# One stage for the sorting, the shared expert and the routed tiles of a decoder layer, with adding transfers in place of a store and a gather

## The edit

One stage, batches six and two, and tiles added in memory.

`assign`, both `shared_half` and `experts` become one stage, `feed_forward`. The sorting opens it; TensorE begins the first shared batch under it. Six shared batches come next, while GpSimd scatters the map; their results go back to x2 in memory. Then come the 72 tiles. A tile is no longer stored to `ys`: GpSimd adds its 128 rows to the rows of x2 in memory, by an indirect transfer with `compute_op=ALU.add`. Each such transfer is issued after the one before it has landed. Empty slots of the map point to spare rows behind x2, one for each slot, and are read from one spare row of xn. Then come the last two shared batches; their rows of x2 are read after all tiles are added. The six finished batches are copied from x2 to the output, memory to memory.

```diff
+EARLY = 6
...
-        zeros = s.sb("zeros", [P, ROUTED * MAPW])
+        blank = s.sb("blank", [P, ROUTED, MAPW])
+        spare = s.sb("spare", [P, ROUTED], I32)
...
+                nc.gpsimd.iota(spare[:], pattern=[[1, ROUTED]], base=B * S, channel_multiplier=ROUTED).then_inc(spare_done, 1)
...
+                nc.gpsimd.tensor_copy(blank[:, :, 0], spare[:]).then_inc(blank_done, 1)
...
+def feed_forward(nc, k, scratch, out):
...
+                load(0)
+                load(1)
+                for n in range(NR):
+                    load_res(n)
+                load(2)
+                for n in range(EARLY):
+                    if 3 + n <= EARLY:
+                        load(3 + n)
+                    store(n, scratch["x2"])
+                    if n + NR < EARLY:
+                        load_res(n + NR)
+                sp.wait_ge(mapped, 16 * 2 * TB)
+                sp.dma_start(mraw[:].rearrange("i p c -> i (p c)"), scratch["map"].rearrange("(i p) c -> i (p c)", p=P)
+                             ).then_inc(map_in, 16)
+                sp.wait_ge(xgturned, ROUTED)
+                if EARLY + 1 < B:
+                    load(EARLY + 1)
+                sp.wait_ge(added, 16 * ROUTED)
+                for n in range(EARLY, min(EARLY + NR, B)):
+                    load_res(n)
+                for n in range(EARLY):
+                    sp.dma_start(rows(orow, n), rows(scratch["x2"], n)).then_inc(passed_on, 16)
...
+                pool.wait_ge(ready, 1)
+                for t in range(TB):
+                    for n in range(2):
+                        pool.indirect_dma_start(scratch["map"], bass.IndirectOffsetOnAxis(
+                            ap=k["slots"][:, n, t:t + 1], axis=0), k["pay"][:, n, t], None).then_inc(mapped, 16)
+
+                pool.wait_ge(tok_done, 2)
+                pool.wait_ge(turned, EARLY + 1)
+                for i in range(NR):
+                    pool.wait_ge(r_out[i], 16 * len(range(i, EARLY, NR)))
+                for i in range(ROUTED + ADD):
+                    if i < ROUTED:
+                        if i >= R:
+                            pool.wait_ge(xgturned, i - R + 1)
+                        pool.indirect_dma_start(xg[:, i % R], None, scratch["xn"],
+                                                bass.IndirectOffsetOnAxis(ap=row[:, i:i + 1], axis=0)
+                                                ).then_inc(xg_in[i % R], 16)
+                    m = i - ADD
+                    if m >= 0:
+
+                        pool.wait_ge(ysb_done, m + 1)
+                        if m > 0:
+                            pool.wait_ge(added, 16 * m)
+                        pool.indirect_dma_start(scratch["x2"], bass.IndirectOffsetOnAxis(ap=tok[:, m:m + 1], axis=0),
+                                                ysb[:, m % R], None, compute_op=ALU.add).then_inc(added, 16)
+                pool.wait_ge(added, 16 * ROUTED)
...
+                turn(0)
+                batches(0, EARLY, min(EARLY + 1, B))
...
+                groups(pe, tile, mybir.EngineType.PE)
...
+                    batches(EARLY, B, B)
...
                     if down:
 
                         jj, qq, i = down
                         e = es[q]
-                        wait_if(dve, y_out[qq], 16 * jj)
-                        dve.wait_ge(y_done, i + 1)
+                        if not isinstance(i, int) or i >= R:
+                            dve.wait_ge(added, 16 * (i - R + 1))
+                        dve.wait_ge(ey_done, i + 1)
...
+                rank()
+                dve.sem_inc(ready, 1)
+                batches(0, EARLY)
...
+        "x2": dram("scratch_x2", [B * S + ROUTED * P, D]),
+        "xn": dram("scratch_xn", [B * S + 1, D]),
...
-        "ys": dram("scratch_ys", [ROUTED * P, D]),
```

More of the change, by code:

```diff
@@ L1547, in experts_of @@
         skip_runtime_bounds_check_because="assign clamps each to 0..NE-1")[1]
-def assign(nc, k):
+def feed_forward(nc, k, scratch, out):
+    ALPHA, LIMIT = 1.702, 7.0
     GATE_STEPS = 20
-    with ExitStack() as c:
[L1557 to L1575, removed]
-        with nc.Block() as block:
@@ new lines, in feed_forward, with rows, flat, back @@
+    TB = B * TT
+    R = 4
+    UP, GATE, DOWN, ADD = 1, 2, 4, 9
+    GROUPS = ROUTED // R
+    NR = 2
+    with ExitStack() as c:
+        s = Scope(nc, c, "ff")
+        xT = s.sb("xT", [P, 2, DK, S])
+        res = s.sb("res", [P, NR, TT, D])
+        xin = s.sb("xin", [P, TT, D])
+        t1, sg = s.sb("t1", [P, S]), s.sb("sg", [P, S])
+        tp, hp, yp = s.ps("tp", [P, DK, S]), s.ps("hp", [P, 2, 2, S]), s.ps("yp", [P, 2, S])
+        xtp, atp = tp[:, 0], tp[:, 1]
+        pre, tot = yp[:, 0], yp[:, 1]
+        made, tri_done, counted, step, pay_0, g_step, exp_done, ready = (s.sem(n) for n in (
+            "made", "tri_done", "counted", "step", "pay_0", "g_step", "exp_done", "ready"))
+        res_in, r_out = ([s.sem(f"{n}{i}") for i in range(NR)] for n in ("res_in", "r_out"))
+        (x_in, turned, xT_done, h1_done, h3_done, t1_done, hh_done, g_done, sg_done, l_done, gs_done, a_done, y_done,
+         res_done, mapped, passed_on) = (s.sem(n) for n in (
+            "x_in", "turned", "xT_done", "h1_done", "h3_done", "t1_done", "hh_done", "g_done", "sg_done", "l_done",
+            "gs_done", "a_done", "y_done", "res_done", "mapped", "passed_on"))
+        xg_in = [s.sem(f"xg_in{i}") for i in range(R)]
+        (xgturned, xgT_done, cwc_done, eh_done, et_done, ehh_done, eg_done, esg_done, egs_done, el_done, ea_done,
+         aturned, aT_done, ey_done, ysb_done, added, map_in, map_turned, tok_done, cwT_done) = (s.sem(n) for n in (
+            "xgturned", "xgT_done", "cwc_done", "eh_done", "et_done", "ehh_done", "eg_done", "esg_done", "egs_done",
+            "el_done", "ea_done", "aturned", "aT_done", "ey_done", "ysb_done", "added", "map_in", "map_turned",
+            "tok_done", "cwT_done"))
+        def rows(a_, b):
+            return a_[b * S:(b + 1) * S].rearrange("(t p) f -> p t f", p=P)
+        def flat(a_):
+            return a_.rearrange("p t d -> p (t d)")
+        orow = out.rearrange("b s d -> (b s) d")
+        def back(j, q, n):
+            jj, qq = j + (q - n) // R, (q - n) % R
+            if isinstance(j, int) and not 0 <= jj < GROUPS:
+                return None
+            return jj, qq, jj * R + qq
+        def groups(eng, tile, engine):
+            def group(j):
+                es = experts_of(nc, engine, k, j) if engine is not None else None
+                for q in range(R):
+                    tile(j, q, es)
+            group(0)
+            group(1)
+            with eng.Fori(2, GROUPS) as j:
+                group(j)
+            group(GROUPS)
+        def wait_if(eng, sem, value):
+            if not isinstance(value, int) or value > 0:
+                eng.wait_ge(sem, value)
+        with ExitStack() as c2:
+            z = Scope(nc, c2, "as")
+            tri, ones = z.sb("tri", [P, P]), z.sb("ones", [P, P])
+            iota_i = z.sb("iota_i", [P, ROUTED], I32)
+            token_i = z.sb("token_i", [P, TB], I32)
+            iota, starts = z.sb("iota", [P, ROUTED]), z.sb("starts", [P, TB])
+            ca, cb = z.sb("ca", [P, NE, 2 * TB]), z.sb("cb", [P, NE, 2 * TB])
+            more, ntiles = z.sb("more", [P, NE, TB]), z.sb("ntiles", [P, NE])
+            na, nb = z.sb("na", [P, 2 * NE]), z.sb("nb", [P, 2 * NE])
+            base, slot, slotm, hit, hitw = (z.sb(n, [P, TB, NE]) for n in ("base", "slot", "slotm", "hit", "hitw"))
+            two, total = z.sb("two", [P, 2, TB]), z.sb("total", [P, TB])
+            ended, ef = z.sb("ended", [P, ROUTED, NE]), z.sb("ef", [P, ROUTED + 8])
+            sel, cw, top, expg, shift, score, biased, above, s2_, s4_, pick = (
+                z.sb(n, [P, TB, NE]) for n in ("sel", "cw", "top", "expg", "shift", "score", "biased", "above", "s2", "s4", "pick"))
+            c0, c1, c2_ = (z.sb(n, [P, TB, 2 * NE]) for n in ("c0", "c1", "c2"))
+            gmax, gsum, ginv, nabove = (z.sb(n, [P, TB]) for n in ("gmax", "gsum", "ginv", "nabove"))
+        hh, g, l, gs, t3 = (s.sb(n, [P, S]) for n in ("hh", "g", "l", "gs", "t3"))
+        a = s.sb("a", [P, 2, MF, S])
+        xgT = s.sb("xgT", [P, R, DK, P])
+        ysb = s.sb("ysb", [P, R, D])
+        cwc = s.sb("cwc", [P, R])
+        mraw = s.sb("mraw", [ROUTED, P, MAPW])
+        tok, row, cwT = s.sb("tok", [P, ROUTED], U32), s.sb("row", [P, ROUTED], U32), s.sb("cwT", [P, ROUTED])
+        xg = xin
+        g2, sg2, l2 = (y[:].rearrange("p (n f) -> p n f", n=2) for y in (g, sg, l))
+        ar = a[:, 0].rearrange("p m (r f) -> p (m r) f", f=FF)
+        aT = a[:, 1].rearrange("p m (r x s) -> p (m r) x s", x=MF, s=P)
+        with nc.Block() as block:
+            @block.sync
+            def _(sp):
+                def load(n):
+                    if n > 0:
+                        sp.wait_ge(turned, n)
+                    sp.dma_start(xin[:], rows(scratch["xn"], n)).then_inc(x_in, 16)
```

(219 more changed lines are left out.)

463 lines of the change are left out of this document (88 added, 375 removed).

## What the kernel has to compute

```python
logits = xt @ gate_w.T
scores = softmax(logits)
idx = top_k(scores + gate_b, 2)[1]
weights = take_along_axis(scores, idx)
cw = sum(one_hot(idx, 8) * weights[..., None], axis=1)
h1 = einsum('td,efd->etf', xt, w1) + b1[:, None, :]
h3 = einsum('td,efd->etf', xt, w3) + b3[:, None, :]
a = swiglu(h1 * h3)
y = einsum('etf,edf->etd', a, w2) + b2[:, None, :]
routed = einsum('te,etd->td', cw, y)
sh = swiglu((xt @ sw1.T + sb1) * (xt @ sw3.T + sb3))
x = x + routed + (sh @ sw2.T + sb2)
```

## Where the time went without the edit

| | |
|---|---|
| time before, median of 3 runs | 1951.55 us (1947.88 to 1952.68) |
| the profiled execution: its own time | 1943.34 us |
| the profiled execution: its span | 1941.7 us |
| mean granted TensorE clock | 0.946 of full speed |
| PE busy | 1686.3 us (87%) |
| DVE busy | 1362.5 us (70%) |
| ACT busy | 1032.3 us (53%) |
| POOL busy | 541.6 us (28%) |

### One profiled run, no edit

How to read it: one execution, slowest core, us unless ns; L and a number is a source line. 1 busy time by engine, 2 the same in 40 slices (tenths; PEclk the granted TensorE clock), 3 DMA queues, 4 the chain that set the end, 5 groups by cost and what they waited for, 6 DMA issues and landing times. The chain is left out here.

```text
span 1941.7 us, 39504 instructions
## 1 busy us (share of the span) xinstructions
PE 1686.3 (87%) x10124; PEld 1020.5 (53%) x10125; DVE 1362.5 (70%) x3897; ACT 1032.3 (53%) x2065; POOL 541.6 (28%) x700
## 2 busy tenths in 40 slices
PE   5883899999889959999999999687396999999896
PEld 3551455555456636556555656476153555555543
DVE  3774777777447759889998999443552878887745
ACT  1332566666545559999999999343221222222221
POOL 0113122222235302213321330254274211211076
PEclk9995899999989979999999999898597999999999
DMA  4997455555377642443434243477121111111174
GB/s 133 265 286 205 86 111 109 103 99 106 42 235 239 219 133 56 97 99 66 99 99 99 65 100 78 126 255 234 45 72 56 51 58 54 54 57 56 41 242 148
DMA packets 361341, 231.79 MB, mean 119 GB/s; under 512 B 220260, under 2 KB 335340, under 8 KB 361196
## 3 DMA queue, kind: packets, MB, share of 16 engines
q1 hardware_dynamic: 339892, 162.22, 32.3%
q0 software_dynamic: 21376, 68.70, 12.2%
HBM read 150.69 MB, written 79.76 MB: 119 GB/s over the span
## 5 line engine op out<-in xcount | busy, mean ns | idle before, releaser
L703 DVE CUSTOM_DVE_ANT_0 xa_neg<-xa_sc,kx_bias 128x512 f32<-128x512 f32 x512 | 337.5, 687 | 59.9 <-PE xa_sc L658 50.3
L750 ACT ACTIVATE xa_prob<-xa_neg,xa_nmax 128x512 f32<-128x512 f32 x512 | 352.3, 722 | 25.1 <-DVE xa_nmax L703 22.5
L668 PE MATMUL xa_ptp<-k_ident,xa_prob 128*128 128x128 f32 x2048 | 313.5, 275 | 2.8 <-ACT xa_prob L750 1.7
L1027 DVE CUSTOM_DVE_ANT_0 sa_neg<-sa_sc,kf_causal 128x128 f32<-128x128 f32 (+3 forms) x512 | 232.3, 489 | 85.1 <-PE sa_sc L949 75.9
L668 PEld LDWEIGHTS xa_ptp<-k_ident,xa_prob 128*128 128x128 f32 x2048 | 250.6, 142 | 64.9 <-issue 20.2
L2065 PE MATMUL ex_hp<-xk_w,ex_xgT 128*128 x576 | 261.3, 597 | 0.0
L1062 ACT ACTIVATE sa_pT<-sa_ring 128x512 f32<-128x512 f32 (+3 forms) x512 | 201.1, 444 | 103.0 <-PE sa_ring L988 94.3
L658 PE MATMUL xa_sc<-xa_ks,xa_qs 96*128 96x512 bf16 x512 | 198.0, 387 | 26.5 <-DMA xa_ks<-scratch_parts 26.4
L736 ACT COPY xa_pT<-xa_ptp 128x512 f32<-128x512 f32 x320 | 183.2, 573 | 0.0
L949 PE MATMUL sa_sc<-sa_ks,sa_qs 96*128 96x128 bf16 (+3 forms) x512 | 154.5, 314 | 19.8 <-DMA sa_ks<-scratch_parts 18.1
L2065 PEld LDWEIGHTS ex_hp<-xk_w,ex_xgT 128*128 128x128 f32 x576 | 104.8, 192 | 104.6 <-issue 104.6
(11 more groups left out here) (244 smaller groups left out, 2907.4 us busy)
## 6 DMA issues: line engine op xcount, KB each, us to landing
scratch_qkv<-ps_qkv SPq DMA_DIRECT2D x32, 384.0 KB, 3.1
scratch_parts<-ps_parts POOLq DMA_DIRECT2D x32, 384.0 KB, 3.8
scratch_parts<-pc_parts POOLq DMA_DIRECT2D x32, 384.0 KB, 2.7
scratch_ys<-ex_ysb SPq DMA_DIRECT2D x72, 128.0 KB, 1.7
ps_src<-scratch_qkv SPq DMA_DIRECT2D x64, 128.0 KB, 4.3
kx_mask<-in_mask_Bx1xSxS_ik_dram SPq DMA_DIRECT2D x8, 1024.0 KB
rt_raw<-in_L_ffn_w_dram SPq DMA_DIRECT2D x16, 512.0 KB
sa_qs<-scratch_parts SPq DMA_DIRECT2D x32, 192.0 KB, 2.9
```

The lines of the kernel that those rows point to most:

```text
L668: last = nc.tensor.transpose(ptp[:, i % NPT, kt * P:(kt + 1) * P], prob[:, i % NP_, kt * P:(kt + 1) * P], k["ident"][:])
L703: nc.vector.tensor_tensor_reduce(out=neg[:, j % NA], in0=sc[:, bank_of(j)], in1=bias[:, t], scale=-1.0, scalar=HUGE, op0=ALU.add, op1=ALU. ...
L750: nc.scalar.activation(prob[:, j % NP_], neg[:, j % NA], ACT.Exp, bias=nmax[:, j % NM:j % NM + 1], scale=-1.0).then_inc(prob_done, 1)
L1027: nc.vector.tensor_tensor_reduce(out=neg[:, j % NSC, 0:W], in0=sc[:, j % NSC, 0:W], in1=k["causal"][:, t, 0:W], scale=-1.0, scalar=HUGE, o ...
```

## On the chip

Change in run time: -1.7%.

The kernel takes 1918.3 us (median of 4, 1916.3 to 1925.0), beside 1952.1 us before in the same comparison: ratio 0.9832, 95% interval 0.9806 to 0.9859, 1.7% faster. The span of the profiled execution is 1917.2 us, only 24.5 less than the 1941.7 of the one before: its sorting begins 12.2 us later, as the stage ahead of it began 5.3 us later and took 6.8 us more in this execution.

What follows compares the result with a forecast made beforehand. TensorE and GpSimd's indirect transfers were taken to set the time. The feed-forward terms summed to 542 us for 578, a gain of 36, of which 32 was kept: 1920 us, range 1902 to 1980.

Steps and rivals of the forecast that it cites:

- The sum: Feed-forward part: sorting 28, batches 111, store and first gather 8, tiles 350, two batches 39, end 6: 542 us for 578.
- store and first gather: Between the early batches and the tiles: last store and first gather take 8 us.
- for a drain or slower start: Whole change: of the gain of 36 us, 32 were kept, to allow for a drain or slower start.
- Removes the gathers and sums, which put GpSimd on the chain: Last stage: its 64 gathers and VectorE's sums go, which put GpSimd on the chain; no separate size given.
- Removes three stage borders; two units run under the sorting: Feed-forward part: three stage borders go; two units of the first batch run under the sorting, saving some 5 us.
- Two batches move to the front: Two shared batches leave the last stage for the front; at TensorE's 19.4 us each, six take 116 us, less some 5.
- The map's scatters and its load hide under the batches: Early batches: the map's scatters and its load hide under the six shared batches; no separate size given.
- The doubt: the adding transfer as a floor of the tile: Tiles: landing of 3.5 to 4.5 us plus about 0.3 is a floor; landing after 5.3 would mean about 1988 us.
- Just hidden: Tiles: the adding transfer's estimated landing of 3.5 to 4.5 us just hides under a tile of 4.58 us.

## Looking back

### Why the prediction came out right, and where its steps were off

**Main cause.** The change made the kernel 1.7% faster (1952.1 to 1918.3 us) because TensorE stands idle less in the feed-forward part: 41.8 us instead of 74.8, while the same 1606 products keep it busy for about 500 us. The part shrank from 577.4 to 540.8 us. The idle time went at four places: 8.3 us in the sorting, 4.9 in the early batches, 4.5 in the wait for the map (row numbers and weights by slot, which the tiles need), 15.4 in the last batches.

**The sum.** The prediction put down sorting 28, six batches 111, store and first gather 8, tiles 350, two batches 39 and the end 6: 542 us. Measured: 29.8, 109.7, 7.7, 349.6, and 44.0 for the last two terms. Every term held within 2 us, and 1920 was forecast for 1918.3. A sum by stretches carried here, since TensorE's work was moved whole from one stretch to another. That 1920 came this near is in part luck. The sum gave 36 us, of which 4 were kept in hand "for a drain or slower start". The feed-forward part showed no such loss (36.7 us saved), and about as much was lost ahead of it, as told at the end.

**"Removes the gathers and sums, which put GpSimd on the chain".** True of the chain, small in price. With the 64 gathers and the sums left out of the kernel before, and nothing else changed, 6 to 7 us went, 7.2 of them in the last stage, though the gathers and the issue time around them were 53% of that stage's chain. TensorE's four batches lay right behind.

**"Removes three stage borders; two units run under the sorting".** A border is the barrier of all engines between two stages; the units are the first products of the shared batches. This is worth more. With the sorting run alone again, the stretch up to the last early batch grew by 7.1 us, where the prediction had credited 5. With the rows of the last two batches loaded, and those of the seventh turned, only after the tiles, as a border does it, the last stretch grew by 9.6 us, of which 2.4 came back in the early batches. These runs' whole times (0.9873 and 0.9867 of before) are not clear of the change's 0.9832 (0.9806 to 0.9859), but they differ from it by the size that the traces show: some 8 and 7 us, with feed-forward parts 8.3 and 6.9 us longer. Gathers, sorting and this border come to some 21 us of the 36.7 if they add up, which no run shows. The border between the early batches and the tiles was not tried by itself, nor was the faster clock (3.7 us less for the same products); what they are worth is left open.

**"Two batches move to the front".** The prediction moved them at TensorE's price, and with six and two that held. It is not a law: split four and four, the changed kernel took 0.9922 of before, and its feed-forward part 20.9 us more. The 64 scatters of the map then outlast the batches (the wait for the map grew from 7.7 to 18.0 us), a load of rows is issued behind the copies to the output (4.6 us of TensorE), and the same products take 4.3 us more. Four in front do not cover the scatters; six do, with some 25 us to spare (the last is issued at 1489.9, the batches end at 1515.9). Five were not tried. With two behind, no load of rows stands behind the copies.

**"The map's scatters and its load hide under the batches".** Half wrong. The scatters hide; the load does not, as SyncE, the engine that issues plain transfers, issues it behind the last batch's store:

```profile
1515.94 0.36 SPq L1671 DMA_DIRECT2D scratch_x<-ff_res  x1
1516.34 0.47 SPq L1685 DMA_DIRECT2D ff_mraw<-scratch_map  x1
1522.45 0.48 PE L1846 MATMUL ff_tp<-k_ident,ff_mraw 72*128 72x72 f32 x2 [7.27 <-DMA ff_mraw<-scratch_map]
```

TensorE waits 7.3 us for it. The term of 8 us for store and first gather happened to cover it.

**The doubt: the adding transfer as a floor of the tile.** Each adding transfer waits for the landing of the one before; it was forecast to land in 3.5 to 4.5 us and to cost 0.3 us more when chained, hidden under a tile of 4.58 us. The landing held (3.8 us), but two of the numbers were off. Where nothing but the chain sets the pace, after the last tile, transfers are issued 4.5 us apart, so a link costs 0.7 us more than its landing; 0.27 us more was seen only for a second transfer of the same tile. And 4.58 us is a mean that includes the end of the tiles; in the middle a tile takes 4.73 us. So the floor is about 4.5 us under a step of 4.73, and the margin is some 0.2 us. Three things show that the floor is there and hidden: 69 of the 72 transfers waited last for VectorE's result, not for the one ahead; with a plain transfer (2.5 us) the tile stayed at 4.58 us; with two adding transfers a tile it rose to 8.40. "Just hidden" was right, and closer than its sum said. By an estimate from these numbers, a landing 1 us later would put the step at 5.5 us and, at 72 x 0.8 us, eat more than the whole gain; with loads in flight beside it, in the last stretch of the run with the border put back, one landing did take 5.4 us.

The Trainium skill, "DMA: Bandwidth & Descriptors", section "Anatomy of one DMA — SWDGE (gpsimd) path", fits one transfer issued from GpSimd as 2.0 us plus its bytes over 436,000 per us, which for 131,072 bytes is an estimate of 2.3 us. The traces come near it for the plain transfer (2.5) and the gather (2.8); for the adding one (3.8) it would be 1.5 us short. The Trainium skill, "DMA: Bandwidth & Descriptors", section "Rules for kernel authors", says that an accumulating transfer reads its destination and writes it later with nothing holding the bytes between, so that the earlier transfer's semaphore must be waited for; that is the wait that makes the chain, and no run here leaves it out.

**What was not foreseen.** The stage before the sorting, from its first turn to the start of the sorting, takes 118.8 to 124.5 us in the six traces with the changed code and 117.7 and 116.2 us in the two with the old: in the mean some 4 us more, and 124.5 is the trace of the change itself. The change also moved the fill of the map and added a spare row there, so some 4 us may be given back. What costs them was not tried.

### What to carry to other kernels

The share of an engine on the chain of waits is not what its removal brings: look at the bound right behind it, here TensorE's own 79 us of batches. Count TensorE's idle time stretch by stretch, and move independent work to where it covers a wait, minding which queue the next load must come through. Where transfers must wait for one another, their landing plus the reissue is a floor per step. Read it where nothing else sets the pace, as behind the last step of a loop, and compare it with the step in the middle of the loop, not with a mean over its ends.

### What the runs showed of the hardware

Adding to memory by an indirect transfer of 128 rows of 1 KB costs 1.3 us of landing (3.8 against 2.5 us) and 0.6 us of GpSimd's issue (1.6 against 1.0). It also takes more of the DMA engines' time: over 200 us of tiles in each kernel, for nearly the same bytes, the packets of GpSimd's queue took 34.8% of the 16 engines' time with adding and 17.4% without (11.08 and 11.11 MB, in 8096 and 4054 packets, gathers included).

After a pause of TensorE its next products were slower. The first 16 of the last batches took 7.1 us where a pause of only 0.9 us came before them, at a granted clock of 1.00. They took 9.95 us in the kernel before without gathers, behind its border: a pause of 7.4 us, then 8 turns and the wait for their copy. There the granted clock was 0.51 in the first 5.8 us of them.

```profile
1873.88 7.11 PE L1767 MATMUL ff_hp<-ff_xT,xk_w 128*128 128x512 f32 x16 [0.90 <-issue]
```
```profile
1849.08 1.97 PE L274 MATMUL sh_tp<-k_ident,sh_xin 128*128 128x128 f32 x8 [7.38 <-DMA sh_xin<-scratch_xn]
...
1852.21 9.95 PE L1807 MATMUL sh_hp<-sh_xT,xk_w 128*128 128x512 f32 x16 [1.16 <-ACT sh_xT L1841]
```
```profile
1852.20:1858.00 5.80, 5.79 (x7) 2.52 (x8) 0.00 (x0) 0.69 (x1) 0.00 (x0) 0.51 0.67 211
```
